# Phase sums one step earlier, ahead of the second norm's split, and the recurrence one step earlier, in a fused gated-recurrence and ternary-MLP block

## What was changed

The phase sum is cut in two, one for each half of the channels; both halves and the rounding are done in step 14 and no longer in step 15. The difference of roundings goes to `rg` and not to `rb`, so that `rb`'s reader on ScalarE (`decay`) isn't waited for. `root_gain` goes from step 4 to step 0, the four reciprocals from steps 2 and 3 to steps 1 to 3, and everything from `gain` to `split_state` one step earlier, `split_state` ahead of the next chunk's `norm_stats`. On ScalarE `denominator`, `magnitude` and `split_state` move one step earlier. `add_squares` on GpSimd is as before.

```diff
 # ScalarE, end of the step
                     if a2 and hm == 0:
                         root()
-                    if a2 and hm == 1:
                         denominator()
...
-                    if a2 and hm == 5:
+                    if a2 and hm == 4:
                         magnitude()
-                    if a2 and hm == 10:
+                    if a2 and hm == 9:
                         split_state(0)
                         split_state(1)
 # VectorE
-                def sum_phase():
-                    dve.wait_ge(sg["g_free"], KD * (b + 1))
-                    for g in range(NG):
-                        V.tensor_scalar(rf[:, g, :], rb[:, g, :], 1.0, turn[:, g:g + 1], ALU.add, ALU.mult)\
-                         .then_inc(sg["turns_ready"], 1)
-                    dve.wait_ge(sg["turns_ready"], NG * (b + 1))
-                    for n, (g, bb) in enumerate(seg):
-                        V.tensor_tensor_scan(phase[:, n, :], rf[:, g, cols(bb)], rf[:, g, cols(bb)], 0.0,
+                def sum_phase(g):
+                    dve.wait_ge(sg["g_free"], KD * b + 2 * g + 2)
+                    V.tensor_scalar(rf[:, g, :], rb[:, g, :], 1.0, turn[:, g:g + 1], ALU.add, ALU.mult)\
+                     .then_inc(sg["turns_ready"], 1)
+                    dve.wait_ge(sg["turns_ready"], NG * b + g + 1)
+                    for bb in range(B):
+                        V.tensor_tensor_scan(phase[:, g * B + bb, :], rf[:, g, cols(bb)], rf[:, g, cols(bb)], 0.0,
                                              ALU.add, ALU.bypass).then_inc(sg["phase_summed"], 1)
+
+                def round_phase():
                     dve.wait_ge(sg["phase_summed"], len(seg) * (b + 1))
                     V.tensor_scalar(phase, phase, ROUND, None, ALU.add).then_inc(sg["phase_rounded"], 1)
                     dve.wait_ge(sg["phase_rounded"], b + 1)
-                    dve.wait_ge(sg["q_ready"], NG * (b + 1))
-                    V.tensor_tensor(by_seg(rb[:, :, :]), phase, ph[:, :, 0:SEQ], ALU.subtract)\
-                     .then_inc(sg["turns_off"], 1)
+                    V.tensor_tensor(by_seg(rg), phase, ph[:, :, 0:SEQ], ALU.subtract).then_inc(sg["turns_off"], 1)
...
                     if f:
                         hidden(hm)
+                    if a1 and hm == 14:
+                        sum_phase(0)
...
                         if hm == 0:
                             wrap_phase()
+                        if hm == 0:
+                            root_gain()
+                        if hm == 1:
+                            invert(0)
                         if hm == 2:
-                            invert(0)
                             invert(1)
+                            invert(2)
                         if hm == 3:
-                            invert(2)
                             invert(3)
+                            gain()
                         if hm == 4:
-                            root_gain()
-                            gain()
-                        if hm == 5:
                             input_i()
                             rotate_in(0)
...
-                        if hm == 9:
+                        if hm == 8:
                             rotate_out(0)
                             rotate_out(1)
+                        if hm == 9:
+                            add_out()
+                            split_state(0)
                         if hm == 10:
-                            add_out()
+                            split_state(1)
                     if a1 and hm == 10:
                         dve.wait_ge(sg["x_in"], 16 * B * (b + 1))
                         norm_stats(0, z, b, "ln1")
-                    if a2 and hm == 11:
-                        split_state(0)
-                        split_state(1)
...
                     if f:
                         hidden_lo(hm)
...
-                    if a1 and hm == 15:
-                        sum_phase()
+                    if a1 and hm == 14:
+                        sum_phase(1)
+                        round_phase()
```

More of the change, by code:

```diff
@@ L970, in wrap_phase @@
                     for g, bb in seg:
-                        V.tensor_tensor_scan(ph[:, g * B + bb, 1:SEQ + 1], rf[:, g, cols(bb)], rb[:, g, cols(bb)], 0.0,
+                        V.tensor_tensor_scan(ph[:, g * B + bb, 1:SEQ + 1], rf[:, g, cols(bb)], rg[:, g, cols(bb)], 0.0,
                                              ALU.add, ALU.subtract).then_inc(sg["phase_wrapped"], 1)
@@ L1143, in iteration @@
                             wrap_phase()
+                        if hm == 0:
+                            root_gain()
+                        if hm == 1:
+                            invert(0)
                         if hm == 2:
-                            invert(0)
                             invert(1)
+                            invert(2)
                         if hm == 3:
-                            invert(2)
                             invert(3)
+                            gain()
                         if hm == 4:
-                            root_gain()
-                            gain()
-                        if hm == 5:
                             input_i()
                             rotate_in(0)
-                        if hm == 6:
+                        if hm == 5:
                             add_in(0)
                             rotate_in(1)
-                        if hm == 7:
+                        if hm == 6:
                             scan(0)
                             add_in(1)
+                        if hm == 7:
+                            scan(1)
                         if hm == 8:
-                            scan(1)
-                        if hm == 9:
                             rotate_out(0)
                             rotate_out(1)
+                        if hm == 9:
+                            add_out()
+                            split_state(0)
                         if hm == 10:
-                            add_out()
+                            split_state(1)
                     if a1 and hm == 10:
```

## The computation

```python
h = _layernorm(x) * (1 + ca) + sa
x = x + ga * recurrent(h)      # x_h = h @ W_in; gates = sigmoid(block_diag_linear(x_h))
                               # a = exp(log_a) * (cos, sin)(a_imag * gate_a)
                               # h_t = a_t * h_{t-1} + sqrt(1 - |a|^2) * gate_x * x_h ; y = h @ W_out
h = _layernorm(x) * (1 + cb) + sb
x = x + gb * ffn(h)            # rms_norm(silu(gate) * up) @ ternary(w_proj), 4 x 512 hidden units
```

## Where the time went without the edit

| | before |
|---|---|
| median of 3 runs | 2240.74 us (2239.32 to 2241.18) |
| profiled execution, its time | 2242.16 us |
| profiled execution, its span | 2240.4 us |
| TensorE matmul busy | 1964.6 us (88%) |
| VectorE busy | 1690.3 us (75%) |
| ScalarE busy | 1142.2 us (51%) |
| GpSimd busy | 683.9 us (31%) |
| TensorE's waits at `w_out` for `split_state` (L1058) | 129.1 us in 16 waits, the longest 17.8 us |
| TensorE's waits at `up` for `hidden` (L1083) | 20.0 us in 29 waits |
| busy of VectorE, stretch 1300 to 1320 us | 19.84 us |
| busy of VectorE, stretch 1384 to 1396 us | 2.42 us |
| granted TensorE clock, 1282 to 1336 us | 1.00 |
| granted TensorE clock, 1336 to 1344, 1344 to 1350 us | 0.69, 0.56 |
| granted TensorE clock, 1350 to 1396 us | 1.00 |

### Its profile

One profiled execution on the slowest core, in us unless ns is written; L12 is line 12 of the kernel. 1 busy time (PEld: TensorE's weight loads), 2 busy tenths in 40 slices (PEclk: granted clock), 3 DMA queues, 4 the chain that ended last, 5 costly groups with the idle time before them and its releaser, 6 DMA issues. The chain is left out here.

```text
span 2240.4 us, 27243 instructions
## 1 busy us (share of the span) xinstructions
PE 1964.6 (88%) x9058; PEld 1079.0 (48%) x9058; DVE 1690.3 (75%) x2448; ACT 1142.2 (51%) x1818; POOL 683.9 (31%) x440
## 2 busy tenths in 40 slices
PE   6551889989898989989898989989898989989898
PEld 4431445545454545545454545545454545545454
DVE  6869795968778695968868695968869595968732
ACT  5674735446362745546362745536362745536242
POOL 3322232423333232323233232323223142323332
PEclk9565999999999999999999999999999999999999
DMA  6410000101010010101000000101010010000000
GB/s 219 131 58 27 19 20 19 38 1 38 19 37 19 19 37 19 37 0 37 19 37 19 19 37 19 37 0 37 19 37 19 19 37 19 35 3 19 20 19 19
DMA packets 47208, 71.94 MB, mean 32 GB/s; under 512 B 6209, under 2 KB 14401, under 8 KB 47170
## 3 DMA queue, kind: packets, MB, share of 16 engines
q1 hardware_dynamic: 47170, 71.46, 9.3%
HBM read 54.67 MB, written 16.78 MB: 32 GB/s over the span
## 5 line engine op out<-in xcount | busy, mean ns | idle before, releaser
L1224 POOL TENSOR_TENSOR hid<-hid 128x512 f32<-128x512 f32 x240 | 387.2, 1613 | 943.2 <-ACT hid L702 943.2
L454 PE MATMUL Y<-wpr,hr 128*128 128x512 f32 x2048 | 564.5, 418 | 0.0
L444 PE MATMUL PU<-h,wgu 128*128 128x512 f16 x2048 | 484.9, 380 | 20.0 <-DVE hb L1083 20.0
L444 PE MATMUL PG<-h,wgu 128*128 128x512 f16 x2048 | 491.3, 381 | 3.7 <-DVE h L941 2.5
L454 PEld LDWEIGHTS Y<-wpr,hr 128*128 128x128 f32 x2048 | 384.5, 189 | 102.0
L696 ACT ACTIVATE hr<-hb 128x512 fp32r<-128x512 f32 x256 | 160.9, 628 | 518.8 <-DVE hb L1083 518.5
L689 ACT ACTIVATE hid<-PG 128x512 f32<-128x512 f32 x256 | 150.1, 586 | 344.6 <-PE PG L444 344.4
L444 PEld LDWEIGHTS PU<-h,wgu 128*128 128x128 bf16 x2048 | 196.9, 98 | 265.8 <-DVE hb L1083 40.1
L309 PE MATMUL PX<-wout,xs 128*128 128x512 f16 x768 | 209.9, 440 | 129.1 <-DVE xs L1058 129.1
L444 PEld LDWEIGHTS PG<-h,wgu 128*128 128x128 bf16 x2048 | 179.5, 98 | 258.1 <-issue 56.7
L1083 DVE SCALAR_TENSOR_TENSOR hb<-PU,hid 128x512 f32<-128x512 f32 x256 | 174.9, 683 | 150.2 <-PE PU L444 141.9
(11 more groups left out here) (162 smaller groups left out, 2483.9 us busy)
## 6 DMA issues: line engine op xcount, KB each, us to landing
z<-in_L_attn_x_dram SPq DMA_DIRECT2D x32, 512.0 KB, 4.1
x1n<-in_L_attn_x_dram SPq DMA_DIRECT2D x32, 512.0 KB, 3.8
out_dram<-x1c SPq DMA_DIRECT2D x32, 512.0 KB, 2.8
x1c<-in_L_ffn_w_gate_up_dram SPq DMA_DIRECT2D x32, 256.0 KB, 3.7
x1c<-in_L_ffn_w_proj_dram SPq DMA_DIRECT2D x16, 256.0 KB, 3.2
x1n<-in_L_wmod_dram SPq DMA_DIRECT2D x3, 1024.0 KB, 5.7
xri<-in_L_wmod_dram SPq DMA_DIRECT2D x3, 1024.0 KB, 6.2
rfg<-in_L_attn_W_in_dram SPq DMA_DIRECT2D x1, 1024.0 KB, 8.7
```

The source lines that it names most:

```text
L444: last = mm(bank[:, :], wgu[:, k, up * H + hm * P:up * H + (hm + 1) * P], h2[:, p, k, :], start=k == p == 0, stop=k == KD - 1 and p == 1)
L454: last = mm(Y[j][:, :], hr[:, hm % 4, p, j * P:(j + 1) * P], wpr[:, hm, :], start=hm == p == 0, stop=hm == HM - 1 and p == 1)
L1224: G.tensor_tensor(ssum[:, :], ssum[:, :], sq[:, :], ALU.add).then_inc(sg["sum_done"], 1)
```

## Forecast, written ahead of the run

VectorE's chain from the end of step 15 to branch_out(0) was taken as the bound. 7.7 less 0.7 us, in about 15 iterations, took 105 us off 2240.7: 2136 us; predicted 2138, range 2105 to 2185 us (8 of 10 cases).

## Timing with the edit

The kernel now needs 3.9% less time.

| | before | after |
|---|---|---|
| median, us | 2240.55 (4 runs) | 2153.66 (4 runs, 2148.64 to 2156.96) |
| ratio, 95% interval | | 0.9611 (0.9588 to 0.9634) |
| profiled execution, time / span, us | 2242.16 / 2240.4 | 2156.96 / 2155.2 |
| VectorE busy | 1690.3 us (75%) | 1704.0 us (79%) |
| waits at `w_out` for `split_state` | 129.1 us in 16 | 6.7 us in 1 |

The account below looks back on a forecast made before the run.

Parts of the forecast that it names:

- What sets the end: VectorE's chain from the end of step 15 to branch_out(0) sets the end; TensorE's own work would allow about 2071 us.
- The sums fit into the idle time of steps 14 and 15: Halves of about 2.2 and 4.1 us just fit VectorE's idle 3.42 and 4.23 us; 0.7 us taken off for overruns.
- The part of the 6.28 us that VectorE can't use: VectorE waits for TensorE's up matmuls and the last projection; with root_gain and one reciprocal as fill, 1.5 us lost.
- Tile 2 of `w_out` starts 7.7 us earlier: TensorE starts tile 2 of w_out at 1346.1 us instead of 1353.82, once branch_out(0) frees the bank.
- The new wait before tile 2: TensorE, done with w_out's first two tiles and a projection near 1343 us, waits some 3 us for branch_out(0).
- Seven us in about 15 iterations, 105 us: Whole program: 7.7 us less 0.7 us an iteration, over about 15 iterations, takes 2240.7 us to 2136 us.

## Looking back

### Why the prediction was right, and where its sum was off

The main cause of the gain, 2240.55 to 2153.66 us, is that VectorE's continuous work from the end of step 15 to `branch_out(0)` in step 12 set the pace of an iteration up to `w_out`, and the change makes that way shorter (80.4 us became 76.1) and TensorE's waits on it cheaper: tile 2 of `w_out` now starts straight behind `branch_out(0)` and not 2.9 us later. 126.3 us an iteration became 119.5 us. It takes both halves. With the recurrence's move alone an iteration took 123.0 us (2200.0 us in all), with the sums' move alone 124.6 us (2222.4 us); the single gains are 3.3 and 1.7 us, both together 6.8 us.

- What sets the end. The prediction said VectorE's chain to `branch_out(0)`. With one 1.22 us operation of the recurrence all but left out of the changed kernel, an iteration fell from 119.5 to 118.4 us. That is shown, by the trace of a single run.
- The sums fit into the idle time of steps 14 and 15. Right but for a little: TensorE's up product of step 15 ends at 1227.00 us, and VectorE's product of step 15, straight behind the last of the moved operations, starts at 1227.36 us, 0.36 us later, where before the change it was 0.04 us later (1396.08 and 1396.12). From tile 2 of `w_out` to the next such product are 42.6 us, where they were 42.3. The prediction had taken 0.7 us off for this; it was 0.3 us.
- The part of the 6.28 us that VectorE can't use. Put at 1.5 us; 80.4 us from the product of step 15 to `branch_out(0)` became 76.1, so 2.0 us weren't used. The largest piece could have been read from the rows of the kernel before: with the sums gone VectorE is done at 1273.49 us and TensorE's up product of step 0 ends at 1275.36 us, 1.87 us later, and `root_gain` and the reciprocal stand behind the product that waits for it, so they can't fill this gap. It measured 1.98 us. The fill was needed all the same: with the sums moved and without `root_gain` and a reciprocal in steps 0 and 1, VectorE idled 5.5 us over five places and 4.5 of the 6.28 us were lost.
- Tile 2 of `w_out` starts 7.7 us earlier. It starts 76.9 us after the product of step 15 and not 84.0, 7.1 us earlier. More than VectorE's 4.3 us, because tile 2 used to start 2.9 us after `branch_out(0)` was done (1350.88 and 1353.82): TensorE was still at the first two tiles, which followed 7.59 us of idling and took 7.78 us and not 5.34. Now it starts 0.06 us after it.
- The new wait before tile 2, some 3 us. It is 2.53 us. But it isn't a lag that a faster VectorE would take away, as was expected of the kernel with one operation left out: there it was still 2.53 us. TensorE is held shortly before, at the up product of step 11, which starts at 1292.78 us as VectorE's product of step 10 ends (1292.04 + 0.68 us), and from there the wait is what VectorE's list takes beyond TensorE's.
- Seven us in about 15 iterations, 105 us, and nothing for the rest of the program: this is the step that failed. The count was right. Between the first gate product and the last tiles 2 and 3 of `w_out` lie 15 iterations, the first of them only as far as its own `w_out`: 263.13 to 2108.51 us before and 272.59 to 2021.75 us after, 96.2 us less, or 6.4 us an iteration. An iteration gained 6.5 to 6.8 us where the clock stayed up, and only 5.1 to 5.4 us in the three where it fell. And the start, which the sum left out, loses 9.5 us in these two profiles, 7.0 us of them by the change. At the end another 1.6 us are lost; the last 16 projection matmuls take 6.72 us there and not 5.53. This gives 96.2 - 9.5 - 1.6 = 85.1 us, but for rounding the difference of the two profiled spans (2240.4 and 2155.2 us).

Why the start loses: in the two iterations before the first MLP chunk there is no MLP to wait for, and VectorE's other work is the quantising of the weights. The sums, now ahead of that work in program order, wait there for the gates from ScalarE. VectorE in the changed kernel:

```profile
151.05 0.49 DVE L953 TENSOR_SCALAR rfg<-rb,turn 128x512 f32<-128x512 f32 x1 [6.07 <-ACT rb L619]
151.57 1.27 DVE L957 TENSOR_TENSOR_SCAN ph<-rfg 128x256 f32<-128x256 f32 x2
154.05 0.49 DVE L953 TENSOR_SCALAR rfg<-rb,turn 128x512 f32<-128x512 f32 x1 [1.21 <-ACT rb L619]
...
157.74 0.95 DVE L889 TENSOR_TENSOR hb<-hb,hid 128x1536 bf16<-128x1536 bf16 x1
```

and in the kernel before:

```profile
144.36 0.96 DVE L890 TENSOR_TENSOR hb<-hb,hid 128x1536 bf16<-128x1536 bf16 x1 [2.71 <-POOL hb L1214]
...
151.07 2.19 DVE L955 TENSOR_SCALAR rfg<-rb,turn 128x512 f32<-128x512 f32 x2 [1.10 <-ACT rb L619]
```

Before, the quantising of one more group of weights (144.36 to 150.0 us) filled the time in which the changed kernel idles 6.07 us. Later the first two tiles of `w_out` wait less, but the next two are held for `branch_out(0)` for 7.6 us. TensorE's `w_out` in the kernel before, and then in the changed one:

```profile
219.27 12.30 PE L309 MATMUL PX<-wout,xs 128*128 128x512 f16 x48 [17.84 <-DVE xs L1058]
```

```profile
218.50 7.91 PE L309 MATMUL PX<-wout,xs 128*128 128x512 f16 x24 [6.68 <-DVE xs L1056]
234.03 6.99 PE L309 MATMUL PX<-wout,xs 128*128 128x512 f16 x24 [7.62 <-DVE yb L1068]
```

Counted from the copy of the gate rows, `w_out` ends 136.3 us later before the change and 143.3 us later with it: the 7.0 us are lost by then. With the old order in these two iterations alone the loss was gone (168.0 us from the copy of the gate rows to the first gate product, beside 167.9 before and 174.9 with the change), and the kernel took 2148.1 us. The kernel with one operation left out, which has the new order too, took 173.0 us for this way. With the sums' move alone this way took 173.9 us, with the recurrence's alone 171.2 us. How the 7.0 us divide when both are made wasn't tried.

The clock is a smaller part of the sum, some 5 us. The prediction let TensorE run at full clock once the long wait is gone. In the changed kernel's profile the clock fell after the 2.53 us wait in 3 of the 14 iterations that have this wait and an MLP; then the 24 matmuls of tiles 2 and 3 took 6.8 to 7.0 us and not 5.35, and the iteration about 121.1 us and not 119.6.

### What to carry to other kernels

Measure a gain an iteration between two fixed points of the trace, count the iterations between them, and sum prologue and tail by themselves: a new order that fits the loop can idle the prologue, where the work that used to fill a gap isn't there. A wait's length is a lag only if the engines run free ahead of it; where one is held to the other just before, it is the length of the program between the two points, and a saving upstream changes the period but not that wait. Two reorderings that each fill the other's holes (work out of a full stretch, fill for the idling that this leaves) are worth more together than one by one.

### What the runs showed of the hardware

A wait of the same length costs the clock in some iterations and not in others. Two rows of the changed kernel, TensorE's tiles 2 and 3 in neighbouring iterations, the first at a granted clock of 1.00 (2.4 GHz):

```profile
1543.25 5.35 PE L309 MATMUL PX<-wout,xs 128*128 128x512 f16 x24 [2.51 <-DVE yb L1068]
...
1662.94 7.04 PE L309 MATMUL PX<-wout,xs 128*128 128x512 f16 x24 [2.54 <-DVE yb L1068]
```

The first stretch, 1543 to 1549 us, shows a clock of 1.00, the second, 1663 to 1670 us, a mean of 0.76, so part of it at the lower level of 1.2 GHz. It happened in 3 of 14 iterations of the changed kernel's profile, in 4 of 14 with the recurrence's move alone, in 6 of 14 with the old order in the set-up and in 8 of 14 with the operation left out, each time for some 1.4 to 1.7 us; it may be why two of the changed kernel's runs took 2149 and 2151 us at a mean clock of 0.964 and two 2157 us at 0.958, which is argued and not shown.

Some of VectorE's operations nearly double in length beside GpSimd's additions. The product at line 1009 (128x1024) takes 1.22 us in the set-up (at 189.91 us), where GpSimd is idle, and 2.31 us in the loop. There GpSimd's addition of the squares, most often 1.27 us long, takes 2.25 us at 1259.12 us, just after VectorE's row at 1259.00 us has started, and VectorE's next row, at 1260.14 us, is the long one.

```profile
1259.12 2.25 POOL L1226 TENSOR_TENSOR hid<-hid 128x512 f32<-128x512 f32 x1 [4.88 <-ACT hid L702]
```

```profile
1259.00 1.23 DVE L1008 TENSOR_TENSOR rd<-rb,xri 128x1024 f32<-128x1024 f32 x1
1260.14 2.31 DVE L1009 TENSOR_TENSOR rfg<-ph,xri 128x1024 f32<-128x1024 f32 x1
1262.38 0.68 DVE L1086 TENSOR_TENSOR hr<-hb,hr 128x512 fp32r<-128x512 f32 x1
```

The Trainium skill, in "SBUF — State Buffer", section Terms, says that the two engines arbitrate for one shared pair of ports and that the loser is blocked for the whole of the other's instruction. By that rule a long row is the operation's own 1.22 us and the wait for GpSimd, and the trace agrees: 1.1 us more, within the 1.27 us of one GpSimd addition, and the next row is short again.
